# A one-layer language tower on eight cores: full products between the class rows' products, class rows on two queues, the last values and the output product in another order

## The chip, the cores and the metric

The kernel runs on all eight cores of one Trainium2 chip, in two dies of four. Each core computes one of eight batches; there is no exchange between them. The metric is the device time in microseconds (us) of the slowest core.

## The reference, cut to what matters

```
h   = embeddings[x] @ tok_kernel                                   # 256 tokens, 256 channels
h  += linear_attention(layernorm(h)) @ proj.T + bias               # 32 heads of 8
q, k, v = split(layernorm(h) @ W_qkv)                              # 16 heads of 16
sim = mean over heads of cos(q, q_guide);  pos = scaled sim > 0.9  # scaled by min and max over all 8 batches
logits = (q / 4) @ k.T
out[token] = softmax(logits over keys of the token's own class and the 5 first tokens) @ v
out[first 5 tokens] = half the sum of the results for both classes
h  += out @ W_proj + b_proj
```

The class (`pos`) of each token hides keys of the other class. Minimum and maximum of `sim` run over all batches, so each core computes `sim` of all eight batches, and the rest for its own batch alone.

## The kernel before, in words

Engines are programmed by hand: each has its own list of instructions in one block, and waits on semaphores that others raise (`wait_ge`). No scheduler orders anything: the order in which an engine's function is written is the order on the engine.

The first two thirds of the run go through the eight batches one after another (embeddings, linear attention, guide similarity). For the core's own batch, queries and keys of the softmax attention are kept as three bfloat16 parts each. DMAs stack the parts in `q_st` and `k_st`, with head and token in the free dimensions: 96 partitions of parts, then two class rows (partitions 96 and 97), then two rows for the maxima (98 and 99). A product over 98 rows gives logits that are already masked, one over 100 rows also has the query's maximum taken off.

The last third is the attention. Its steps, as TensorE (PE) issues them:

- Similarity's extrema and the class of each token (L1423 to L1435), with full products of a matrix of ones between them. `keep_warm` (L1049 to L1051) issues these: 128x128 float32 products into a bank that nobody reads. The trace shows two records for each.
- `classes`: ScalarE (ACT, L602) and VectorE (DVE, L960) write the class rows of head 0. SyncE (SP, L301 to L304) then copies them to the other 15 heads with two DMAs, one for `q_st`, one for `k_st`.
- Heads 0 to 3: `logits_of_parts` (L1301, 96 rows) for all four, then `classes_added` (L1308), which adds the class rows by a product over 2 rows. It reads head 0's class rows, so it need not wait for the two DMAs. Then `first_logits` (L1330, L1333) for the 5 first tokens.
- Heads 4 to 15: `logits_by_query`. Heads 4 to 7 take the same two steps, heads 8 to 15 one product over 98 rows (L1321), behind a wait on `class_in` (both DMAs). Each head's product is two instructions. DVE takes the largest logit of each query (`largest`, L967), which frees the bank.
- For each group of four heads: GpSimd (POOL; DVE for the last group) splits the maxima into two bfloat16 parts, PE turns them (`send_max`, L1349), ACT negates them (`minus_max`, L607), SP sends them into rows 98 and 99 of `q_st` (L309).
- `logits_by_key` (L1361, 100 rows) gives the logits with keys on partitions, ACT takes their exponentials (`exps`, L612), `weighted_values` (L1377) multiplies them with the values. `group_out` (L1018, DVE) copies a group's result to SBUF, `to_tokens` (L1390) turns it, `normalise` (L1000 to L1013, DVE) divides.
- Output: `turn_att` turns the attention's result (L1395). Its first half (heads 0 to 7) is split by DVE into two reduced-precision parts (L1027, L1029) and multiplied with the likewise split `w_fproj` (`first_out_product`, L1402, three products). The second half is copied by ACT (`save_att`) and multiplied in plain float32 (L1407). DVE adds the residual (L1037), SP stores.

Of the kernel before, what the change touches and what calls it, by code (L numbers as in the profile page):

```python
# [16 lines left out]
P = 128  # L17
# [16 lines left out]
def lm_tower(nc, x, embeddings, tok_kernel, tok_kernel_t, attn_qkv_t, attn_proj_bias, attn_proj_t, attn_bias,  # L34
# [25 lines left out]
    with ExitStack() as ctx:  # L60
# [59 lines left out]
        w_fproj = pair("w_fproj", [P, KC, C])  # L120
# [63 lines left out]
        att_t = pair("att_t", [P, S])  # L184
        att_last = loop_emb[:, 3 * C:3 * C + S]
# [3 lines left out]
        def sems(*names):  # L189
# [16 lines left out]
        projt_hi, projt_lo, fqkv_hi, fqkv_lo, fproj_hi, fproj_lo = sems(  # L206
            "projt_hi", "projt_lo", "fqkv_hi", "fqkv_lo", "fproj_hi", "fproj_lo")
# [29 lines left out]
        resid_ready, attt_tr, att_hi, att_split, out_mm, last_ready, out_stored = sems(  # L237
            "resid_ready", "attt_tr", "att_hi", "att_split", "out_mm", "last_ready", "out_stored")
# [27 lines left out]
        def _(sp):  # L266
# [51 lines left out]
        def _(pool):  # L318
# [54 lines left out]
            def second_of_ffn(i):  # L373
# [8 lines left out]
                else:  # L382
# [48 lines left out]
        def _(act):  # L431
# [75 lines left out]
            def own_batch(b):  # L507
# [108 lines left out]
            def save_att(n, bank, tokens):  # L616
                act.wait_ge(attt_tr, n + 2)
                nc.scalar.activation(att_last[:, tokens], ps[:, bank, tokens], ACT.Copy).then_inc(att_hi, 1)
# [13 lines left out]
            for h in range(8, FH):  # L632
                exps(h)
            for i, t in enumerate((1, 0)):
                save_att(i, BA1[i], slice(t * P, (t + 1) * P))

        @block.vector
        def _(dve):
# [377 lines left out]
            def group_out(g):  # L1016
# [7 lines left out]
            group_out(2)  # L1024

            dve.wait_ge(attt_tr, 1)
            nc.vector.tensor_copy(att_t[0][:, :], ps[:, BA0, 0:S]).then_inc(att_split, 1)  # L1027
            dve.wait_ge(att_split, 1)
            nc.vector.tensor_tensor(att_t[1][:, :], ps[:, BA0, 0:S], att_t[0][:, :].bitcast(F32),  # L1029
                                    ALU.subtract).then_inc(att_split, 1)  # L1030
            normalise(2, BT[2])
            group_out(3)
# [8 lines left out]
        def _(pe):  # L1041
# [5 lines left out]
            WARM_VALUES, WARM_SUM, WARM_CLASS, WARM_MAX = 4, 3, 3, 1  # L1047
# [264 lines left out]
            def logits_by_query(h):  # L1312
                pe.wait_ge(max_ready, turn_of(h - GH if h < GH + 3 else h - 3))
                if h < 2 * GH:
                    logits_of_parts(h)
                    classes_added(h)
                else:
                    if h == 2 * GH:
                        pe.wait_ge(class_in, 32)
                    for t in range(T):  # L1320
                        ins = mm(ps[:, unit_bank(h), t * S:(t + 1) * S], q_st[0:ROW_MAX, h, t * P:(t + 1) * P],  # L1321
                                 k_st[0:ROW_MAX, h, :], start=True, stop=True)
                    ins.then_inc(s1_mm, 1)
# [226 lines left out]
```

## Time and profile before

| what | value |
|---|---|
| runs | 120.94 us median of 3 (120.47 to 121.71) |
| profiled execution, its own time | 121.03 us |
| its span on the slowest core (core 7) | 119.1 us |
| spans of the eight cores | 115.6 to 119.1 us |
| busy PE, DVE, ACT, POOL | 112.8, 80.3, 59.2, 40.6 us |

All views are of that one execution. The span is counted from the first to the last instruction of a core; every position below is in us from the start of that core's span. In a timeline a row reads: start, length, engine, line, operation, output<-inputs, shapes, count; what stands in brackets is the idle time before it and who ended it. Lengths of pipelined matmuls contain the way through the array, so the next row starts before a row has ended: what a product costs on PE is the distance from start to start. "PEclk" is the granted clock of TensorE: 1.00 is 2.4 GHz, 0.50 is 1.2 GHz.

### The profile page before, as it was taken

The page shows a single profiled execution, that of the slowest core. Times are in us where ns is not written, and L with a number is a line of the kernel's source. Part 1 is how long each engine was busy: PE and PEld are TensorE (multiplying, and loading weights), DVE is VectorE, ACT ScalarE, POOL GpSimd, SP SyncE. Part 2 cuts the span into 40 slices and gives each one's busy share as a digit, 9 for nine tenths or more (in the row PEclk, how much of TensorE's full clock was granted, in tenths as well). Part 3 has the DMA queues.
Part 4 walks back from the last instruction along what each step waited for, and adds up shares of the span by engine and source line. Part 5 has one row for each costly group of instructions (what it writes and reads, how often), then busy time and mean ns, then how long its engine had stood idle before and what let it go on. Part 6 is the DMA issues. An engine that isn't in the chain of part 4 may idle for free.

```text
span 119.1 us, 2597 instructions; the slowest of 8 cores (115.6 to 119.1 us)
## 1 busy us (share of the span) xinstructions
PE 112.8 (95%) x979; PEld 89.1 (75%) x979; DVE 80.3 (67%) x267; ACT 59.2 (50%) x120; POOL 40.6 (34%) x61
## 2 busy tenths in 40 slices
PE   5999999999999999999999998999999999999981
PEld 5986787879989889999979897969773654244450
DVE  1436934775289999796698979887559758235742
ACT  1213186457249675672977767234611165567210
POOL 2787840188804967713447231002001101000000
PEclk9999999999999999999999999999999555569999
DMA  4793240561700100100056666640000000000002
GB/s 56 153 293 96 77 121 6 121 211 29 180 1 0 41 14 0 44 0 6 1 80 63 62 65 83 106 82 1 0 3 7 1 6 1 1 1 0 0 6 88
DMA packets 6966, 6.27 MB, mean 53 GB/s; under 512 B 815, under 2 KB 6186, under 8 KB 6954
## 3 DMA queue, kind: packets, MB, share of 16 engines
q1 hardware_dynamic: 5896, 4.66, 20.3%
q0 software_dynamic: 512, 1.05, 3.2%
q10 hardware_dynamic: 546, 0.39, 1.0%
q8 instruction: 8, 0.13, 0.5%
q14 instruction: 4, 0.03, 0.1%
HBM read 4.20 MB, written 0.26 MB: 38 GB/s over the span
## 4 chain that ended last, share of the span: by engine, by line
PE 88%; DVE 6%; ACT 2%; issue 2%; DVEq 0%
PE ps L1087 10%; PE ps L1153 8%; PE ps L1079 7%; PE ps L1051 7%; PE ps L1120 7%; PE ps L1361 6%; PE ps L1094 5%; PE ps L1377 5%; PE ps L1321 3%; PE ps L1128 2%; PE ps L1188 2%; PE ps L1109 2%; PE ps L1390 2%; PE ps L1301 2%; PE ps L1308 2%
## 5 line engine op out<-in xcount | busy, mean ns | idle before, releaser
L330 POOL DMA_INDIRECT emb<-in_embeddings,ids x16 | 15.4, 962 | 4.9 <-issue 2.9
L369 POOL TENSOR_TENSOR gq_part<-gq_part,gq_bias 128x544 f32<-128x544 f32 x6 | 8.2, 1362 | 17.7 <-ACT gq_part L488 17.6
L495 ACT ACTIVATE kv<-ps,rs 128x512 f32<-128x512 f32 x16 | 10.7, 687 | 3.8 <-PE ps L1087 3.4
L612 ACT ACTIVATE ex<-ps 128x512 f32<-128x512 f32 x16 | 9.0, 595 | 6.9 <-PE ps L1361 6.8
L967 DVE TENSOR_REDUCE mx<-ps 128x2 f32<-128x512 f32 x16 | 10.2, 685 | 2.6 <-PE ps L1321 1.8
L1051 PE MATMUL ps<-ones 128*128 128x128 f32 x54 | 10.4, 344 | 1.3 <-DVE kv L642 1.3
L1051 PEld LDWEIGHTS ps<-ones 128*128 128x128 f32 x54 | 9.4, 254 | 1.5 <-DVE kv L642 1.3
L1120 PE MATMUL ps<-vk,q_t 128*128 128x144 f32 x64 | 9.1, 286 | 0.0
L1120 PEld LDWEIGHTS ps<-vk,q_t 128*128 128x128 f32 x64 | 8.4, 190 | 0.0
L1361 PE MATMUL ps<-q_st,k_st 100*128 100x256 bf16 x32 | 8.0, 371 | 0.0
L1087 PE MATMUL ps<-qkv_emb_hi,emb_t_hi 128*128 128x512 f32 x16 | 7.1, 442 | 0.2 <-issue 0.2
L778 DVE TENSOR_SCALAR den<-ps,eps_sd 128x32 f32<-128x32 f32 x16 | 3.3, 247 | 5.8 <-PE ps L1120 5.1
L505 ACT ACTIVATE mix_t_hi<-ps 128x512 fp32r<-128x512 f32 x7 | 4.2, 598 | 5.2 <-PE ps L1128 3.9
L474 ACT ACTIVATE gq_sq<-gq 128x512 f32<-128x512 f32 x7 | 4.4, 629 | 4.2 <-DVE gq L720 4.2
L1361 PEld LDWEIGHTS ps<-q_st,k_st 100*128 100x128 bf16 x32 | 3.2, 121 | 4.4 <-issue 1.9
L1087 PE MATMUL ps<-qkv_emb_hi,emb_t_lo 128*128 128x512 f32 x16 | 6.3, 393 | 0.0
L1087 PE MATMUL ps<-qkv_emb_lo,emb_t_hi 128*128 128x512 f32 x16 | 6.3, 391 | 0.0
L426 POOL CAST mxs<-mx 128x8 bf16<-128x8 f32 x3 | 0.6, 189 | 15.8 <-DVE mx L967 15.8
L1377 PE MATMUL ps<-ex,v_st 128*32 128x261 f32 x64 | 5.9, 456 | 0.0
L1153 PE MATMUL ps<-gq_mix_hi,mix_t_hi 128*128 128x272 f32 x28 | 5.1, 303 | 0.6 <-ACT mix_t_hi L505 0.4
L790 DVE TENSOR_TENSOR mix<-ps,rden 128x256 f32<-128x256 f32 x14 | 5.3, 419 | 0.2
L1079 PE MATMUL ps<-gq_gram_hi,emb_t_hi 128*128 128x400 f32 (+1 forms) x16 | 5.3, 331 | 0.1
(252 smaller groups left out, 298.2 us busy)
## 6 DMA issues: line engine op xcount, KB each, us to landing
fqkv<-in_ffn_qkv SPq DMA_DIRECT2D x1, 768.0 KB
q_st<-qk_parts SPq DMA_DIRECT2D x12, 64.0 KB
k_st<-qk_parts SPq DMA_DIRECT2D x12, 64.0 KB
aqkv<-in_attn_qkv_t SPq DMA_DIRECT2D x1, 512.0 KB
aproj_b<-in_attn_proj_bias SPq DMA_DIRECT2D x1, 257.0 KB
fq<-in_ffn_qkv SPq DMA_DIRECT2D x1, 256.0 KB
aqkv<-in_attn_qkv_t ACTq DMA_DIRECT2D x1, 256.0 KB
emb<-in_embeddings,ids POOLq DMA_INDIRECT x16, 3.9
```

Of the source, the lines that this page charges most:

```text
L330: nc.gpsimd.indirect_dma_start(out=emb[:, n, :], out_offset=None, in_=embeddings, in_offset=bass.IndirectOffsetOnAxis(ap=ids[:, n:n + 1].b ...
L369: nc.gpsimd.tensor_tensor(gq_part[:, b % 3, :, :], gq_part[:, b % 3, :, :], gq_bias[:, :].unsqueeze(1).to_broadcast([P, T, GW]), ALU.add). ...
L495: nc.scalar.activation(kv[:, t, :, :, 0:QP].rearrange("p k j c -> p (k j) c"), ps[:, BK + t, :].rearrange("p (k c) -> p k c", c=QP), ACT.R ...
L612: nc.scalar.activation(ex[:, h // GH, h % GH, :, 0:S], ps[:, BL[h % 3], :].rearrange("p (t q) -> p t q", t=T), ACT.Exp).then_inc(ex_ready, 1)
L967: nc.vector.tensor_reduce(mx[:, g, j:T * GH:GH], ps[:, unit_bank(h), :].rearrange("p (t q) -> p t q", t=T), axis=AX.X, op=ALU.max).then_in ...
L1051: mm(ps[:, bank, 0:P], ones[:, :], ones[:, :], start=True, stop=True)
L1079: ins = mm(ps[:, BD + t, cols], emb_tile(b, t, e), gq_gram[w][:, cols], start=(e + w == 0), stop=(e == 1))
L1087: ins = mm(ps[:, BK + t, :], emb_tile(b, t, e), qkv_emb[w][:, C:3 * C], start=(e + w == 0), stop=(e == 1))
L1120: ins = mm(ps[:, BN + t, k * (P + AH):(k + 1) * (P + AH)], q1_t[:, k, t * P:(t + 1) * P], vk[:, k, :], start=True, stop=True)
L1153: ins = mm(ps[:, BD + t, 0:GW], mix_t[e][:, k, t * P:(t + 1) * P], gq_mix[w][:, k, :], start=(b > 0 and e + w + k == 0), stop=(e == 1 and ...
L1361: ins = mm(ps[:, BL[h % 3], t * S:(t + 1) * S], k_st[:, h, t * P:(t + 1) * P], q_st[:, h, :], start=True, stop=True)
L1377: ins = mm(ps[QP * j:QP * (j + 1), BPV[g], 0:NQ], v_st[:, t, GH * g + j, :], ex[:, g, j, t, :], start=(t == 0), stop=(t == T - 1))
```

## The change

1. **Class rows.** In `classes_added` for heads 1, 2 and 3, one full product of ones follows each head (`keep_warm(WARM_MAX if h else 0, ...)`). Three more (`WARM_STACK`) stand between `first_logits` and head 4.
2. **Two queues.** SP copies the class rows of `q_st`, ACT's own queue those of `k_st`.
3. **Heads 4 to 7** take one product over 98 rows like the later ones. The wait for both DMAs moves from head 8 to head 4. `send_max(0)` moves from behind head 6 to behind head 4, and single full products now stand behind heads 5, 7, 8, 9 and 10 (before: 8 and 9). On ACT the exponential of the first tokens goes ahead of `minus_max(0)`.
4. **Last group.** `weighted_values(3, 0)` goes ahead of `to_tokens(2)`, and ACT instead of DVE does `group_out(2)` and `group_out(3)`.
5. **Output product** in plain float32 throughout: `w_fproj`, its two conversions (ACT in batch 6, POOL after it) and DVE's split of `att_t` are gone; ACT copies the turned half.

In PE's list, around the class rows, before (L1301 parts, L1308 and L1333 class rows, L1330 first tokens' parts, L1349 maxima):

```order
L1301 MATMUL ps<-k_st,q_st 128x256 x8
L1308 MATMUL ps<-k_st,q_st 128x256 x8
L1330 MATMUL ps<-k_st,q_reg 32x256 x16
L1333 MATMUL ps<-k_st,q_reg 32x256 x4
L1301 MATMUL ps<-k_st,q_st 128x256 x2
L1308 MATMUL ps<-k_st,q_st 128x256 x2
L1301 MATMUL ps<-k_st,q_st 128x256 x2
L1308 MATMUL ps<-k_st,q_st 128x256 x2
L1301 MATMUL ps<-k_st,q_st 128x256 x2
L1308 MATMUL ps<-k_st,q_st 128x256 x2
L1349 MATMUL ps<-ident_bf,mxs 8x128 x2
```

The same place now (lines of the changed kernel: L1300 and L1321 are the class rows, L1043 the full products of ones, L1309 the 98-row product, L1337 the maxima):

```order
L1300 MATMUL ps<-k_st,q_st 128x256 x4
L1043 MATMUL ps<-ones 128x128
L1300 MATMUL ps<-k_st,q_st 128x256 x2
L1043 MATMUL ps<-ones 128x128
L1300 MATMUL ps<-k_st,q_st 128x256 x2
L1043 MATMUL ps<-ones 128x128
L1318 MATMUL ps<-k_st,q_reg 32x256 x16
L1321 MATMUL ps<-k_st,q_reg 32x256 x4
L1043 MATMUL ps<-ones 128x128 x3
L1309 MATMUL ps<-k_st,q_st 128x256 x2
L1337 MATMUL ps<-ident_bf,mxs 8x128 x2
```

Six full products came in ahead of head 4, the 2-row products of heads 4 to 7 went, and the first maxima are turned two heads earlier.

In PE's list at the end, before, from the second half of group 2's values (L1377 values, L1395 turned result, L1390 `to_tokens`, L1402 and L1407 output product):

```order
L1377 MATMUL ps<-ex,v_st 32x261 x4
L1395 MATMUL ps<-ident,emb 128x128 x2
L1390 MATMUL ps<-ident,gq_part 128x128 x2
L1390 MATMUL ps<-ident,gq_part 5x128
L1377 MATMUL ps<-ex,v_st 32x261 x8
L1402 MATMUL ps<-w_fproj_hi,att_t_hi 128x256
L1402 MATMUL ps<-w_fproj_lo,att_t_hi 128x256
L1402 MATMUL ps<-w_fproj_hi,att_t_lo 128x256
L1390 MATMUL ps<-ident,gq_part 128x128 x2
L1390 MATMUL ps<-ident,gq_part 5x128
```

The same place now (L1365 values, L1384 turned result, L1379 `to_tokens`, L1391 output product):

```order
L1365 MATMUL ps<-ex,v_st 32x261 x4
L1384 MATMUL ps<-ident,emb 128x128 x2
L1365 MATMUL ps<-ex,v_st 32x261 x4
L1379 MATMUL ps<-ident,gq_part 128x128 x2
L1379 MATMUL ps<-ident,gq_part 5x128
L1365 MATMUL ps<-ex,v_st 32x261 x4
L1391 MATMUL ps<-fproj,emb 128x256
L1379 MATMUL ps<-ident,gq_part 128x128 x2
L1379 MATMUL ps<-ident,gq_part 5x128
```

Half of the last group's values moved ahead of `to_tokens(2)`, and one float32 product stands for three.

The diff, cut to its core:

```diff
             sp.wait_ge(class_put, 2)
-            for st in (q_st, k_st):
-                src = st[ROW_CLASS:ROW_MAX, 0:1, 0:S].to_broadcast([2, FH - 1, S])
-                sp.dma_start(st[ROW_CLASS:ROW_MAX, 1:FH, 0:S], src).then_inc(class_in, 16)
+            sp.dma_start(q_st[ROW_CLASS:ROW_MAX, 1:FH, 0:S],
+                         q_st[ROW_CLASS:ROW_MAX, 0:1, 0:S].to_broadcast([2, FH - 1, S])).then_inc(class_in, 16)
...
-            pool.wait_ge(fproj_hi, 1)
-            nc.gpsimd.tensor_tensor(w_fproj[1][:, :, :], fproj[:, :, :], w_fproj[0][:, :, :].bitcast(F32),
-                                    ALU.subtract).then_inc(fproj_lo, 1)
...
-                if b == 6:
-                    act.wait_ge(fproj_in, 16)
-                    nc.scalar.activation(w_fproj[0][:, :, :], fproj[:, :, :], ACT.Copy).then_inc(fproj_hi, 1)
...
+            act.wait_ge(class_put, 2)
+            act.dma_start(k_st[ROW_CLASS:ROW_MAX, 1:FH, 0:S],
+                          k_st[ROW_CLASS:ROW_MAX, 0:1, 0:S].to_broadcast([2, FH - 1, S])).then_inc(class_in, 16)
...
+            def group_out(g):
+                act.wait_ge(pv_mm, g + 1)
+                nc.scalar.activation(pv[:, g, :], ps[:, BPV[g], 0:NQ], ACT.Copy).then_inc(pv_last, 1)
...
-            minus_max(0)
             act.wait_ge(max_ready, GH + 1)
             nc.scalar.activation(ex_reg[:, :], ps[:, BR, 0:S], ACT.Exp, bias=less_reg[:, 0:1]).then_inc(exr_ready, 1)
+            minus_max(0)
             exps(0)
...
+            group_out(2)
+            save_att(1, BA0, 0, slice(0, S))
+            group_out(3)
             for i, t in enumerate((1, 0)):
-                save_att(i, BA1[i], slice(t * P, (t + 1) * P))
+                save_att(2 + i, BA1[i], 1, slice(t * P, (t + 1) * P))
...
             def logits_by_query(h):
                 pe.wait_ge(max_ready, turn_of(h - GH if h < GH + 3 else h - 3))
-                if h < 2 * GH:
-                    logits_of_parts(h)
-                    classes_added(h)
-                else:
-                    if h == 2 * GH:
-                        pe.wait_ge(class_in, 32)
+                if h == GH:
+                    pe.wait_ge(class_in, 32)
...
             for h in range(GH):
                 classes_added(h)
+                keep_warm(WARM_MAX if h else 0, BL[0])
             pe.wait_ge(qx_ready, NG)
             first_logits()
+            keep_warm(WARM_STACK, BL[0])
+
+            logits_by_query(4)
+            send_max(0)
+            logits_by_query(5)
+            keep_warm(WARM_MAX, BL[0])
+            logits_by_query(6)
+            turn_first_exps()
+            for h in range(7, 11):
                 logits_by_query(h)
+                keep_warm(WARM_MAX, BL[0])
...
             turn_att(BA0, 0, range(T))
+            weighted_values(3, 0)
             to_tokens(2, BT[2])
-            for t in range(T):
-                weighted_values(3, t)
-            pe.wait_ge(fproj_lo, 1)
-            pe.wait_ge(att_split, 2)
-            first_out_product(1)
+            weighted_values(3, 1)
+            pe.wait_ge(fproj_in, 16)
+            pe.wait_ge(att_saved, 1)
+            out_product(1, 0)
             to_tokens(3, BT[3])
-            first_out_product(0)
+            out_product(0, 0)
```

## Rows read from the trace of the kernel before

**Rows 1.** The page: granted clock in 40 slices of 2.98 us, in tenths.

```profile
PEclk9999999999999999999999999999999555569999
```

**Rows 2.** Spans and mean granted clock, one core of each kind.

```profile
core 1: 115.6 us, clock 0.966
core 7: 119.1 us, clock 0.943
```

**Rows 3.** Busy time by stretch, core 7: stretch, PE, PEld, DVE, ACT, POOL, PEclk, DMA, GB/s.

```profile
84.00:86.00 2.00, 1.78 (x12) 1.53 (x13) 0.90 (x7) 1.24 (x2) 0.00 (x0) 1.00 0.00 0
88.00:90.00 2.00, 2.00 (x31) 1.17 (x30) 1.61 (x3) 0.00 (x0) 0.00 (x0) 1.00 0.06 11
92.00:94.00 2.00, 1.81 (x10) 1.11 (x9) 1.40 (x5) 0.80 (x2) 0.00 (x0) 0.58 0.01 2
```

**Rows 4.** Timeline of PE on core 7, class stage and after.

```profile
85.81 0.94 PE L1051 MATMUL ps<-ones 128*128 128x128 f32 x6
86.67 0.38 PE L1435 MATMUL ps<-ident_bf,pos 128*2 128x128 bf16 x4
86.99 1.05 PE L1301 MATMUL ps<-k_st,q_st 96*128 96x256 bf16 x8
87.97 1.04 PE L1308 MATMUL ps<-k_st,q_st 2*128 2x256 bf16 x8
88.94 0.62 PE L1330 MATMUL ps<-k_st,q_reg 96*32 96x256 bf16 x16
...
89.71 0.39 PE L1301 MATMUL ps<-k_st,q_st 96*128 96x256 bf16 x2
90.03 0.39 PE L1308 MATMUL ps<-k_st,q_st 2*128 2x256 bf16 x2
...
93.78 0.63 PE L1051 MATMUL ps<-ones 128*128 128x128 f32 x2
94.21 0.64 PE L1321 MATMUL ps<-k_st,q_st 98*128 98x256 bf16 x2
...
102.73 0.38 PE L1349 MATMUL ps<-ident_bf,mxs 128*8 128x128 bf16 x2
```

**Rows 5.** Timeline of DVE on core 7, maxima of heads 0 to 6.

```profile
88.39 2.48 DVE L967 TENSOR_REDUCE mx<-ps 128x2 f32<-128x512 f32 x4 [0.81 <-PE ps L1308]
...
91.13 1.88 DVE L967 TENSOR_REDUCE mx<-ps 128x2 f32<-128x512 f32 x3
```

**Rows 6.** Timeline of PE on core 1.

```profile
85.98 1.05 PE L1301 MATMUL ps<-k_st,q_st 96*128 96x256 bf16 x8
...
95.61 0.38 PE L1349 MATMUL ps<-ident_bf,mxs 128*8 128x128 bf16 x2
...
98.48 0.39 PE L1361 MATMUL ps<-q_st,k_st 100*128 100x256 bf16 x2
98.71 0.38 PE L1321 MATMUL ps<-k_st,q_st 98*128 98x256 bf16 x2
...
100.67 0.28 PE L1349 MATMUL ps<-ident_bf,mxs 128*8 128x128 bf16 x2 [0.45 <-DVE mxs L990]
```

**Rows 7.** Timeline of DVE on core 1, copies of the first exponentials, heads 11 to 15.

```profile
92.73 0.39 DVE L980 COPY ex<-ps 128x80 f32<-128x80 f32 x2 [0.74 <-PE ps L1340]
...
96.99 3.22 DVE L967 TENSOR_REDUCE mx<-ps 128x2 f32<-128x512 f32 x5 [1.43 <-PE ps L1321]
```

**Rows 8.** First stretch on core 7 without the class rows' DMAs (columns as in Rows 3).

```profile
90.50:91.00 0.50, 0.50 (x5) 0.11 (x3) 0.50 (x2) 0.00 (x0) 0.06 (x1) 1.00 0.00 0
```

**Rows 9.** Chain that ended last, core 7, start, length, what.

```profile
110.76 0.44 DVE gq_part L1018
...
111.25 0.55 PE ps L1390 x3
...
112.82 0.55 PE ps L1402 x3
...
113.37 0.56 PE ps L1390 x3
```

More of the change, by code:

```diff
@@ L119, in lm_tower @@
         w_fqkv = pair("w_fqkv", [P, KC, 3 * C])
-        w_fproj = pair("w_fproj", [P, KC, C])
         ids = sb("ids", [P, NB * T], I32)
@@ L183, in lm_tower @@
         attx = loop_emb[0:REG, T * C:(T + 1) * C].rearrange("p (h d) -> p h d", h=FH)
-        att_t = pair("att_t", [P, S])
-        att_last = loop_emb[:, 3 * C:3 * C + S]
+        att_t = loop_emb[:, 6 * C:6 * C + KC * S].rearrange("p (k t) -> p k t", k=KC)
         resid = sb("resid", [P, T, C])
@@ L614, in exps, with save_att @@
                                      ACT.Exp).then_inc(ex_ready, 1)
-            def save_att(n, bank, tokens):
-                act.wait_ge(attt_tr, n + 2)
-                nc.scalar.activation(att_last[:, tokens], ps[:, bank, tokens], ACT.Copy).then_inc(att_hi, 1)
-            minus_max(0)
+            def group_out(g):
+                act.wait_ge(pv_mm, g + 1)
+                nc.scalar.activation(pv[:, g, :], ps[:, BPV[g], 0:NQ], ACT.Copy).then_inc(pv_last, 1)
+            def save_att(n, bank, k, tokens):
+                act.wait_ge(attt_tr, n)
+                nc.scalar.activation(att_t[:, k, tokens], ps[:, bank, tokens], ACT.Copy).then_inc(att_saved, 1)
             act.wait_ge(max_ready, GH + 1)
             nc.scalar.activation(ex_reg[:, :], ps[:, BR, 0:S], ACT.Exp, bias=less_reg[:, 0:1]).then_inc(exr_ready, 1)
+            minus_max(0)
             exps(0)
@@ L1046, in _ @@
             WARM_TOK, WARM_GRAM, WARM_FOLD, WARM_EMB = 6, 2, 5, 2
-            WARM_VALUES, WARM_SUM, WARM_CLASS, WARM_MAX = 4, 3, 3, 1
+            WARM_VALUES, WARM_SUM, WARM_CLASS, WARM_MAX, WARM_STACK = 4, 3, 3, 1, 3
             def keep_warm(n, bank):
@@ L1313, in logits_by_query @@
                 pe.wait_ge(max_ready, turn_of(h - GH if h < GH + 3 else h - 3))
-                if h < 2 * GH:
-                    logits_of_parts(h)
-                    classes_added(h)
-                else:
-                    if h == 2 * GH:
-                        pe.wait_ge(class_in, 32)
-                    for t in range(T):
-                        ins = mm(ps[:, unit_bank(h), t * S:(t + 1) * S], q_st[0:ROW_MAX, h, t * P:(t + 1) * P],
-                                 k_st[0:ROW_MAX, h, :], start=True, stop=True)
-                    ins.then_inc(s1_mm, 1)
+                if h == GH:
+                    pe.wait_ge(class_in, 32)
+                for t in range(T):
+                    ins = mm(ps[:, unit_bank(h), t * S:(t + 1) * S], q_st[0:ROW_MAX, h, t * P:(t + 1) * P],
+                             k_st[0:ROW_MAX, h, :], start=True, stop=True)
+                ins.then_inc(s1_mm, 1)
             def first_logits():
@@ L1398, in turn_att, with out_product @@
                 ins.then_inc(attt_tr, 1)
-            def first_out_product(t):
-                for e, w in (HI_HI, HI_LO, LO_HI):
-                    mm(ps[:, BO[t], 0:C], att_t[e][:, t * P:(t + 1) * P], w_fproj[w][:, 0, :], start=(e + w == 0),
-                       stop=False)
-            def last_out_product(t):
-                return mm(ps[:, BO[t], 0:C], att_last[:, t * P:(t + 1) * P], fproj[:, 1, :], start=False, stop=True)
+            def out_product(t, k):
+                return mm(ps[:, BO[t], 0:C], att_t[:, k, t * P:(t + 1) * P], fproj[:, k, :], start=(k == 0),
+                          stop=(k == KC - 1))
             pe.wait_ge(q_ready, NB)
@@ L1507, in _ @@
             for i, t in enumerate((1, 0)):
-                pe.wait_ge(att_hi, 1 + i)
-                last_out_product(t).then_inc(out_mm, 1)
+                pe.wait_ge(att_saved, 2 + i)
+                out_product(t, 1).then_inc(out_mm, 1)
 def kernel(x, L0_tok_embeddings, L0_tok_project_kernel, L0_attn_qkv_weight, L0_attn_proj_weight,
```

28 lines of the change are left out of this document (6 added, 22 removed).

## The prediction

> **What bounds the kernel now.** The page first: PE is busy for 112.8 of 119.1 us, so PE's rate sets the time. But in the slices its granted clock is half in numbers 32 to 35 (92.3 to 104 us) and lies between in the next [rows 1]. Next the list of cores: they come in two kinds, 115.6 us at a mean clock of 0.966 and 119.1 us at 0.943 [rows 2]. By these means core 7 runs (1 − 0.943) × 2 × 119.1 = 13.6 us at 1.2 GHz, core 1 some 7.9. The slowest core sets the time.
>
> Then the stretches around the fall on core 7: clock 1.00 in 88 to 90, 0.58 in 92 to 94 [rows 3]. PE was busy for 2.00 of 2.00 us ahead of the fall, so it isn't idleness. The timeline says what it did [rows 4]: from 87.97 us products over 2 rows (L1308), then the first tokens' products of 32 columns (L1330), then products over 96 and over 2 rows in turn. Earlier, in 84 to 86, PE was even idle for 0.22 us, yet had full products of ones in between, and the clock stayed at 1.00 [rows 3, 4]. This is the reading on which the forecast rests: thin products let the clock fall, and full ones between them hold it.
>
> What a low clock costs: a pair of products starts 0.23 us after the one before on core 1 at 98.48 (high clock) [rows 6], a full product of ones takes 0.43 us on core 7 at 93.78 (low clock) [rows 4].
>
> **Points of reference.** I set zero at the first product of the parts, 86.99 us on core 7 [rows 4]. What is ahead of it keeps its place: the conversions of `w_fproj` that go there (one instruction on ACT, one on POOL) lie where PE is busy anyway, and I count them at nothing. From zero to the turn of the last maxima (L1349 at 102.73) are 15.7 us [rows 4], from there to the end of the span 119.1 − 102.7 = 16.4 us. On core 1, whose clock was back by then, that last piece takes 115.6 − 100.7 = 14.9 us [rows 2, 6]. The own time of the execution, 121.0 us, is 1.9 us above its span and 0.1 above the median of the runs.
>
> **The class rows, on PE, from zero.** Eight part products take 0.97 us, eight 2-row products 0.97 us [rows 4]. Added are three full products. Six records (three products) before L1435 take from 85.81 to 86.67, 0.86 us [rows 4]. Each change between forms costs too: a 2-row pair takes 0.24 us in the row of eight, but 0.32 among others (89.71 to 90.03) [rows 4], so 0.08 for each of five changes, 0.4 us. The first tokens' products take 0.77 us (88.94 to 89.71) [rows 4]. Three more full products are 0.86 us. Sum: 0.97 + 0.97 + 0.86 + 0.4 + 0.77 + 0.86 = 4.8 us, where head 4 began at 2.7 us before. Its pair takes 0.3, and DVE sees it some 0.1 us later: 5.2 us. Now it sees head 4 at 91.13 − 86.99 = 4.1 us [rows 5]. So DVE starts head 4 about 1.1 us later than before. That is the price.
>
> **The two queues.** Head 4 now waits for both copies. They had landed by about 90.5 us, since in 90.5 to 91.0 the DMA share is 0.00 [rows 8]: 3.5 us from zero, and two queues won't make it later. PE wants them at 4.8 us. Cost nothing, with 1.3 us of cover; beyond that each us late is a us of the time.
>
> **Heads 4 to 15, on DVE.** If the clock holds, PE is no longer the bound up to the last maxima: it has 8 us of products for heads 4 to 15 and the first keys (pairs at 0.23, full ones at 0.29), DVE has more. Three heads take 1.9 us [rows 5], the two copies 0.4 [rows 7], of which I count 0.3, as instructions overlap at their ends: head 7 starts at 5.2 + 1.9 + 0.3 = 7.4 us. Nine heads follow: five take 3.22 us on core 1 [rows 7], so 0.64 each, 5.8 us: 13.2 us. Core 1 shows a wait of 1.43 us before head 11 [rows 7], when PE did the keys at the low clock. At the high one PE has two key pairs, one turn of maxima, one key pair and head 11's own pair between heads 10 and 11, and a full product: 4 × 0.23 + 0.3 + 0.3 = 1.5 us, started 1.3 us before DVE is done with head 10; I keep 0.2 us of wait. Then the last maxima are split, 0.5 us (heads done at 96.99 + 3.22 = 100.2, turned at 100.67 [rows 6, 7]): 13.2 + 0.2 + 0.5 = 13.9 us, against 15.7. The bounds: DVE gets head 4 as early as now and never waits, 12.6; the wait before head 11 stays at 1.4, 15.1.
>
> A second chain could stop it: maxima of group 1 turned, negated, sent, then used by the keys of head 4. On core 1 this took at most 98.48 − 95.61 = 2.9 us [rows 6]. Now it would have about 2.4 us of other work beside it; 0.4 us of PE's idle time is my estimate, and head 15 comes after it, just in time for DVE. I leave it at zero and in the range.
>
> **From the last maxima to the end.** 14.9 us as on core 1, all at the high clock, less what the new order at the end gives. In the chain PE ends the second group's values at 110.7, DVE copies until 111.20, PE turns them at 111.25, multiplies until 112.82, and turns the last group at 113.37, behind another copy [rows 9]. With half of the last values (0.5 us) and the turn of the first half (0.3) in the place of that wait, PE stands at 111.55, turns (0.55) to 112.1, multiplies (0.5) to 112.6; ACT copies the group by 113.1. The turn comes at 113.15 in place of 113.37: −0.2 us. ACT's copy for DVE's 0.44 I count as equal; ACT is idle there. The plain float32 product stands where three short ones took 0.55 [rows 9], before a wait: nothing. Bounds 0 and −0.5 (the whole wait).
>
> **Sum.** On core 7: 15.7 → 13.9 is −1.8; 16.4 → 14.7 is −1.7. Together −3.5: 121.0 − 3.5 = 117.5, and from the median 117.4 us. Bounds: 12.6 and −0.5 give −3.1 − 2.0, 115.9 us; 15.1 and 0 give −0.6 − 1.5, 118.9. Its own range, by what I find likely within, is 116.2 to 118.4.
>
> **The rivals.**
>
> *The clock falls all the same, and the full products are only work.* For it: PE was busy throughout and the clock fell [rows 3]; nothing in this trace holds full products next to 2-row ones in this very mixture. Against it: 84 to 86 us. Then PE is the bound: +6 full products at 0.29 and +3 at 0.43, +0.4 for changes, less four 2-row pairs of 0.32 and what these pairs' neighbours gain (4 × 0.1), less 0.2 at the end: 1.7 + 1.3 + 0.4 − 1.3 − 0.4 − 0.2 = +1.5 us, 122.5 us: slower. The two kinds of cores say from where it decides: 13.6 against 7.9 us of low clock go with 32.1 against 29.6 us from zero to the end, 0.44 us for each us. So 1.5 us are won back by 3.4 us less of low clock; the change is slower if the slowest core stays low for over 10 us. The Trainium skill leans this way: "TensorE: Matmul & The Clock Gate", Part 1, has the clock follow how busy PE has lately been and warns of idle gaps alone. By that rule a PE without gaps would not gain from filler products, and this rival would be the forecast; the fall behind a stretch that was busy for 2.00 of 2.00 us [rows 3] speaks against the rule, as far as busy time is meant.
>
> *The clock falls once, and comes back early on every core*, as now on core 1. Then the slowest core takes core 1's 115.6 − 86.0 = 29.6 us [rows 2, 6] from its own zero, so 87.0 + 29.6 + 1.9 = 118.5, plus 0.6 us, some half of the added work, less 0.2: 118.9 us. For it: the mixture of heads and keys after head 7 stays thin in part (maxima of 8 columns). Against it: on core 1 the clock was back and stayed with the same products.
>
> *The copies are late.* If ACT's queue starts slowly, head 4 waits. With a landing 1 us past the cover: 118.4 us. For it: a wait moved four heads forward; against it: 1.3 us of cover.
>
> **How the numbers follow.** Clock holds: 0.78, at 117.4 us. Falls with no use: 0.07, at 122.5. Falls once: 0.08, at 118.9. Copies late: 0.07, at 118.4. A measurement can tell about 1% (1.2 us) from no change. The range 116.2 to 119.2 us takes in the last two and some of their spread, and leaves out the slower rival and the ends of the bounds. Faster by over 1% (under 119.7) is the first, the third, the fourth less a little: 0.90; same 0.04; slower 0.06.
>
> **What would show each step.** Right: PEclk at full in all slices on every core; all eight spans within about 1.5 us, since the two kinds vanish; DVE takes head 4 about 5.2 us after the first part product, without an idle time of over 0.5 us from head 7 to head 15; the last maxima turn at 13.9 us; from there 14.7 us. Wrong: a slice of half clock in 90 to 106; PE idle before head 4 on `class_in`; DVE idle of over 1 us before head 11; an idle PE before the keys of head 4 that delays head 15.

## The result, and the profile after

The changed kernel takes 119.17 us (median of 4 runs, 118.56 to 119.49), the kernel before 120.88 us beside it (4 runs, 120.47 to 121.71). The ratio is 0.984, 95% interval 0.980 to 0.987. The profiled execution's own time is 119.01 us, its longest span 117.3 us (core 5), so 1.7 us lie outside the span. Medians here and below are over all executions, while a ratio compares fast runs alone, those within 1.5% of the fastest of their kernel and without one die slowed at a lower clock.

The page's row of granted clocks, which answers to [rows 1], and the list of cores, which answers to [rows 2]:

```profile
PEclk9999999999999999999999999999999679999997
```

```profile
core 0: 116.0 us, clock 0.981
core 1: 115.6 us, clock 1.000
core 2: 116.6 us, clock 0.980
core 3: 114.6 us, clock 1.000
core 4: 115.1 us, clock 0.993
core 5: 117.3 us, clock 0.979
core 6: 115.8 us, clock 0.978
core 7: 117.0 us, clock 1.000
```

Before, four slices lay at half clock and a fifth between. Now two slices lie between. So the low clock is shorter, but it hasn't gone. Four cores (0, 2, 5, 6) lie near 0.98. Core 4's 0.993 comes from the end of its span, from about 113.6 us on, when PE has no more work. Core 7 is the second slowest although its clock never fell.

Busy time by stretch on core 5, which answers to [rows 3] (stretch, PE, PEld, DVE, ACT, POOL, PEclk, DMA, GB/s):

```profile
88.00:90.00 2.00, 2.00 (x15) 1.18 (x14) 1.19 (x3) 0.13 (x1) 0.00 (x0) 1.00 0.03 5
...
91.50:92.00 0.50, 0.50 (x9) 0.36 (x6) 0.14 (x1) 0.00 (x0) 0.39 (x2) 0.86 0.00 0
92.00:94.00 2.00, 2.00 (x11) 1.31 (x11) 0.52 (x2) 0.47 (x1) 0.00 (x0) 0.50 0.03 8
```

PE was busy all the time again when the clock fell. The timeline of PE says what runs slowly; it answers to [rows 4]. First core 5, where the clock fell at about 91.9 us:

```profile
87.56 1.05 PE L1293 MATMUL ps<-k_st,q_st 96*128 96x256 bf16 x8
...
91.74 1.56 PE L1043 MATMUL ps<-ones 128*128 128x128 f32 x6
93.09 0.63 PE L1309 MATMUL ps<-k_st,q_st 98*128 98x256 bf16 x2
```

Then core 4, where it held:

```profile
86.79 1.05 PE L1293 MATMUL ps<-k_st,q_st 96*128 96x256 bf16 x8
...
90.96 0.94 PE L1043 MATMUL ps<-ones 128*128 128x128 f32 x6
91.74 0.38 PE L1309 MATMUL ps<-k_st,q_st 98*128 98x256 bf16 x2
...
100.38 0.28 PE L1337 MATMUL ps<-ident_bf,mxs 128*8 128x128 bf16 x2
...
109.45 0.55 PE L1379 MATMUL ps<-ident,gq_part 128*128 128x128 f32 x3
```

Both have the same list. Core 4 reaches head 4 (L1309) 91.74 − 86.79 = 4.95 us from zero, core 5 after 93.09 − 87.56 = 5.53 us, and from there its products are slow until the clock is back. DVE on core 4, which answers to [rows 5, 7]:

```profile
91.09 0.42 DVE L974 TENSOR_REDUCE less_reg<-ps 128x1 f32<-128x256 f32 x1 [0.41 <-PE ps L1321]
92.16 1.89 DVE L967 TENSOR_REDUCE mx<-ps 128x2 f32<-128x512 f32 x3 [0.65 <-PE ps L1309]
93.96 0.38 DVE L980 COPY ex<-ps 128x80 f32<-128x80 f32 x2
94.26 5.66 DVE L967 TENSOR_REDUCE mx<-ps 128x2 f32<-128x512 f32 x9
```

Nine heads in one row of 5.66 us: the wait of 1.43 us before head 11 [rows 7] is gone. On core 5 DVE waits for head 4 for 1.48 us:

```profile
93.77 0.69 DVE L967 TENSOR_REDUCE mx<-ps 128x2 f32<-128x512 f32 x1 [1.48 <-PE ps L1309]
```

In us, by the prediction's own points:

| core | zero | to the last maxima's turn | from there to the end | clock fell |
|---|---|---|---|---|
| before, 7 | 86.99 | 15.74 | 16.35 | yes, and back late |
| before, 1 | 85.98 | 14.69 | 14.94 | yes, and back early |
| after, 4 | 86.79 | 13.59 | 14.74 | no |
| after, 7 | 88.62 | 13.59 | 14.77 | no |
| after, 5 | 87.56 | 14.92 | 14.78 | yes, for about 3.4 us |

### The profile page after: what moved, and what is told of

Read it like the earlier page. It is cut to its first block, busy times and chain, and to the rows that moved or that the text cites. A ratio compares the mean times of both kernels' runs of the same rounds, so it can differ in the third digit from the quotient of the medians.

```text
span 117.3 us, 2610 instructions; the slowest of 8 cores (114.6 to 117.3 us)
## 1 busy us (share of the span) xinstructions
PE 110.3 (94%) x987; PEld 88.9 (76%) x987; DVE 78.9 (67%) x263; ACT 59.3 (51%) x122; POOL 39.8 (34%) x60
## 4 chain that ended last, share of the span: by engine, by line
PE 79%; DVE 9%; DMA 6%; issue 2%; ACT 1%; SPq 0%; DVEq 0%
PE ps L1079 10%; PE ps L1145 8%; PE ps L1071 7%; PE ps L1112 7%; DMA aqkv<-in_attn_qkv_t 6%; PE ps L1086 5%; PE ps L1043 5%; DVE mx L967 4%; PE ps L1365 3%; PE ps L1349 3%; PE ps L1120 2%; PE ps L1180 2%; PE ps L1101 2%; PE ps L1309 2%; PE ps L1203 2%
## 5 line engine op out<-in xcount | busy, mean ns | idle before, releaser
L326 POOL DMA_INDIRECT emb<-in_embeddings,ids x16 | 15.9, 994 | 5.7 <-issue 2.7
L1043 PE MATMUL ps<-ones 128*128 128x128 f32 x72 | 14.0, 333 | 1.3 <-DVE kv L642 1.3
L1043 PEld LDWEIGHTS ps<-ones 128*128 128x128 f32 x72 | 11.8, 236 | 2.2 <-DVE kv L642 1.3
L412 POOL COPY q_reg<-q_st 96x20 bf16<-96x20 bf16 x4 | 0.6, 198 | 15.3 <-DMA k_st<-qk_parts 15.3
L1349 PE MATMUL ps<-q_st,k_st 100*128 100x256 bf16 x32 | 5.5, 275 | 0.1
L1309 PE MATMUL ps<-k_st,q_st 98*128 98x256 bf16 x24 | 5.2, 309 | 0.3
```

Source lines behind the costliest of these rows:

```text
L326: nc.gpsimd.indirect_dma_start(out=emb[:, n, :], out_offset=None, in_=embeddings, in_offset=bass.IndirectOffsetOnAxis(ap=ids[:, n:n + 1].b ...
L1043: mm(ps[:, bank, 0:P], ones[:, :], ones[:, :], start=True, stop=True)
L1349: ins = mm(ps[:, BL[h % 3], t * S:(t + 1) * S], k_st[:, h, t * P:(t + 1) * P], q_st[:, h, :], start=True, stop=True)
```

## The experiments

Each kernel is timed against the kernel before on the same chip. There were three chips: e1 to e4, e5 to e8, and e9 to e12 share one each, so times are compared within a group, and ratios across. The ratios are rough: most have an interval of 1.5 to 4% in width. What a step costs is therefore read from the traces, as the time from zero. A "core-execution" is one core in one execution. One with a mean clock under 0.99 counts as a fall. The highest mean that counts is 0.986, the lowest that doesn't 0.992; where such a core has a trace, as core 4 above with 0.993, its clock is low at the end of the span alone.

### One part of the change at a time

**The end alone** (`e4_tail_only`): parts 4 and 5 of the change.

```diff
+            weighted_values(3, 0)
             to_tokens(2, BT[2])
-            for t in range(T):
-                weighted_values(3, t)
...
+            weighted_values(3, 1)
...
+            out_product(1, 0)
```

> The kernel before with parts 4 and 5 of the change alone (last group's values ahead, copies on ACT, plain float32 output product, no conversions of w_fproj). By the sum: 0.2 us less from the last maxima to the end, nothing anywhere else; the clock falls on all eight cores as before; time 120.7 us. Rival D (the conversions of w_fproj were in the way in the batches' stage): the first part product also comes 0.5 us earlier, time 120.2 us.

It took 120.29 us (120.0 to 121.22), beside 121.16 for before. Before's runs there range from 118.96 to 127.9 us, so the 0.9 us between the medians settle nothing, and the trace decides. The clock fell on all 8 cores in each execution. The seven cores whose clock was back by the last maxima need 14.75 to 14.78 us from there, where before took 14.91 on core 4 and 14.94 on core 1. So the end is worth 0.15 to 0.2 us. In the changed kernel the turn of the last group (L1379 on core 4) starts 109.45 − 100.38 = 9.07 us behind the turn of the last maxima. In the kernel before, on core 1, it was 109.90 − 100.67 = 9.23 us [rows 6]:

```profile
109.90 0.55 PE L1390 MATMUL ps<-ident,gq_part 128*128 128x128 f32 x3
```

**Heads 4 to 7 in one step, alone** (`e7_one_step`):

```diff
-                if h < 2 * GH:
-                    logits_of_parts(h)
-                    classes_added(h)
-                else:
-                    if h == 2 * GH:
-                        pe.wait_ge(class_in, 32)
+                if h == GH:
+                    pe.wait_ge(class_in, 32)
```

> The kernel before with heads 4 to 7 in one product over 98 rows alone (the wait for the copies moves to head 4, the order stays, no full product is added, both copies on SP). Theory A2: the clock still falls on all eight cores, but comes back after 3.4 or 6.8 us on each, as it does in the changed kernel without full products; 28.8 us (short fall) to 29.9 us from the first part product to the end; time 118.3 to 119.3 us: nearly all that the whole change brings. Rival E: falls as long as before, 13.7 us on some cores, time 120.5 us or more.

120.9 us (119.47 to 121.03), ratio 0.992 (0.983 to 1.002). The expectation missed: it had the falls short and the time at 118.3 to 119.3 us. Every core falls in every execution, and in the profile the clock stays low for 6.8 us or more on each. A wait appears on PE ahead of head 4, here on core 1:

```profile
90.55 0.81 PE L1317 MATMUL ps<-k_st,q_st 98*128 98x256 bf16 x6 [1.10 <-DVE mx L967]
```

The row names DVE's maxima, the last event before it. But head 4 waits for head 0's maximum alone, the first of DVE's row of four, and for the copies of the class rows. So it is the copies that PE waits for, until 90.55 − 86.65 = 3.9 us from zero. On core 2 the row itself names the copy:

```profile
90.58 1.23 PE L1317 MATMUL ps<-k_st,q_st 98*128 98x256 bf16 x5 [1.28 <-DMA k_st<-k_st]
```

**The full products of the class stage, alone** (`e5_full_only`): the kernel before with the six products, heads 4 to 7 in two steps.

```diff
                 classes_added(h)
+                keep_warm(WARM_MAX if h else 0, BL[0])
...
             first_logits()
+            keep_warm(WARM_STACK, BL[0])
```

> The kernel before with the six full products ahead of head 4 alone; heads 4 to 7 still take 96-row and 2-row products in turn. Theory A2 (each part takes away some of the thin stretch; no single part is enough): the clock still falls on most cores, later or for a shorter time than in the kernel before, some core at 13.7 us of low clock; DVE gets head 4 about 0.9 us later; 29.5 us from the first part product to the end with one short fall, 32 us with a long one; time 119.5 to 121.5 us, no better than before. Rival E (the full products were what shortened the falls in the changed kernel): four cores at most fall, for 3.4 us, time 118.8 us.

121.98 us (120.0 to 122.54), ratio 0.996 (0.983 to 1.008). Of 32 core-executions 18 had a fall. In its profile:

```profile
core 2: 119.4 us, clock 0.950
core 3: 117.3 us, clock 0.985
core 4: 116.4 us, clock 1.000
core 5: 119.8 us, clock 0.957
```

The full products hold the clock on more cores, and where they don't they are only work: core 5 took 104.83 − 86.35 = 18.48 us to the last maxima, core 4 14.81. On core 5 the clock fell while the three full products behind the first tokens' ran, and stayed low for about 10.2 us, with the 96-row and 2-row products of heads 4 to 7 at half speed behind them:

```profile
90.53 1.57 PE L1051 MATMUL ps<-ones 128*128 128x128 f32 x6
91.89 0.64 PE L1301 MATMUL ps<-k_st,q_st 96*128 96x256 bf16 x2
92.46 0.60 PE L1308 MATMUL ps<-k_st,q_st 2*128 2x256 bf16 x2
```

On core 3 the clock held until all 2-row products of heads 4 to 7 were through and fell only then, for about 3.4 us:

```profile
94.00:95.00 1.00, 0.68 (x6) 0.41 (x5) 0.06 (x1) 0.45 (x1) 0.00 (x0) 0.88 0.00 0
```

**All of the change but the six full products** (`e1_no_full`):

```diff
                 classes_added(h)
-                keep_warm(WARM_MAX if h else 0, BL[0])
...
             first_logits()
-            keep_warm(WARM_STACK, BL[0])
```

> The changed kernel without the six full products ahead of head 4 (three between the class rows' products, three behind the first tokens' products); those behind heads 5, 7, 8, 9 and 10 stay. Theory A (thin products let the clock fall, full ones between them hold it): PEclk falls on all eight cores within some 6 us of the first part product, where the changed kernel has it on four; time 119.5 to 121 us. Rival B (the full products do nothing; what helped is that the 2-row products of heads 4 to 7 went): at most four cores fall, DVE gets head 4 about 0.9 us earlier, the piece from the first part product to the end is 27.6 us where the clock stays up, and the time is 118.3 us.

118.14 us (117.37 to 119.14), ratio 0.984 (0.965 to 1.003). The clock fell in 30 of 32 core-executions, as theory A had it. But the time is rival B's, no longer than the changed kernel's. (The falls don't tell thin products from idle time: PE also stands idle here for 1.24 to 1.42 us before head 4.) In its profile six cores need 28.63 to 28.73 us from zero to the end, and the two whose clock was low for longer, 29.7 and 29.9; the changed kernel's held cores need 28.34 to 28.40, its fallen ones 29.44 to 29.70. Two rows of core 1 say where the six products went:

```profile
90.82 0.38 PE L1309 MATMUL ps<-k_st,q_st 98*128 98x256 bf16 x2 [1.29 <-DMA k_st<-k_st]
```

```profile
91.24 0.69 DVE L967 TENSOR_REDUCE mx<-ps 128x2 f32<-128x512 f32 x1 [0.28 <-PE ps L1309]
```

Without them DVE has head 4 91.24 − 86.74 = 4.5 us from zero, not 5.4. It would have it earlier still if PE didn't wait for the copies. In the changed kernel a short fall costs 1.1 to 1.3 us (14.69 to 14.92 against 13.59 us to the last maxima). So a core that falls briefly without the six products ends only 0.3 us behind one that holds with them, and 0.8 to 1.0 us ahead of one that falls with them.

### Is the held clock a matter of luck?

**The changed kernel again** (`e10_changed_again`), beside the next ones, without an edit. (The expectation speaks of seven executions; there were four.)

> The changed kernel again, timed beside the next three on one chip. Theory A (the held clock is a matter of each core's luck here): in its seven executions so far with a clock listed for every core the clock fell on none to four of the eight cores; again some executions have no fall, some have one to four, the median lies at 118.3 to 119.4 us and the phase is 28.4 us on held cores, 29.4 to 29.7 on the others. Rival B (the four falls of its first profile were an accident of that chip): no core falls in any execution, 117.4 us.

118.01 us (117.19 to 118.99), ratio 0.981 (0.972 to 0.990): theory A's picture, 0.3 us under the median that it gave. Its six executions had falls on 3, 2, 0, 2, 1 and 0 cores, the first four 4, 0, 2 and 1: together 15 of 80 core-executions, and only three executions of ten in which all eight cores held. The held cores of its profile need 28.34 to 28.37 us, the others 29.39 to 29.76. One of the two executions without a fall took 117.19 us, the fastest; the other took 118.99, the slowest of the six, with one core's span at 117.2 and the others' at 114.5 to 115.8 us.

**Two full products after each class head** (`e2_two_each`):

```diff
-                keep_warm(WARM_MAX if h else 0, BL[0])
+                keep_warm(2, BL[0])
```

> The changed kernel with two full products behind the class rows' product of each of heads 0 to 3 (eight in place of three). Theory A: no core falls, PEclk 1.00 on all eight between 80 and 110 us. Price: five products of 0.29 us more ahead of head 4, so 28.4 + 1.5 = 29.9 us from the first part product to the end on every core, time 119 to 120 us. Rival B (full products do not matter): again three to five cores fall, and the slowest is at 31 us from the first part product, time 120.5 to 121.5 us.

118.88 us (118.61 to 120.69), ratio 0.993 (0.988 to 0.999). No fall in 80 core-executions. From zero to the end every core needs 29.75 to 29.78 us. So more full products do hold the clock, and they cost every core as much as a fall costs in the changed kernel (29.44 to 29.70).

### One queue or two?

**Both copies on SyncE** (`e6_one_queue`, and the same kernel once more beside the changed one, `e11_one_queue_again`):

```diff
-            sp.dma_start(q_st[ROW_CLASS:ROW_MAX, 1:FH, 0:S],
...
+            for st in (q_st, k_st):
+                src = st[ROW_CLASS:ROW_MAX, 0:1, 0:S].to_broadcast([2, FH - 1, S])
+                sp.dma_start(st[ROW_CLASS:ROW_MAX, 1:FH, 0:S], src).then_inc(class_in, 16)
...
-            act.dma_start(k_st[ROW_CLASS:ROW_MAX, 1:FH, 0:S],
```

> The changed kernel with both copies of the class rows on SP. The sum has the second queue at nothing: the copies land within 0.3 us of where they do on two queues, PE does not wait for them before head 4, the piece from the first part product is 28.4 us where the clock stays up; time 118.5 to 119.5 us. Rival F (two queues do land earlier and head 4 needed it): head 4 starts over 0.3 us later, time 0.3 to 0.6 us longer.

> The changed kernel with both copies of the class rows on SyncE's queue. Theory A (the two copies share DMA engines, so a second queue brings nothing; PE reaches head 4 after both have landed either way): within 0.3% of the changed kernel beside it, falls on as many cores. Rival B (ScalarE's queue disturbs something, since the first one-queue run was 0.8 us faster than the changed kernel on another chip): 0.5 us or more faster than the changed kernel beside it.

118.35 us (117.27 to 119.42), ratio 0.972 (0.964 to 0.981), and 118.52 us (117.58 to 118.63), ratio 0.985 (0.977 to 0.992). The first looked like a gain over the changed kernel; side by side with it (118.01 us) there is none, and none in falls: 12 of 80 against 15 of 80. There one queue is 0.5 us slower by the medians, 0.4% where at most 0.3% was expected, but the two ranges overlap, and in all three profiles a core whose clock holds starts head 4 4.95 us from zero. These runs tell no gain of the second queue.

### Class rows by full-depth products

If thin products let the clock fall, the thing to mend is the product. The 2-row product reads partitions 96 and 97. A second tile `q_cls` holds the class rows there and zeros in partitions 0 to 95, so a product over 98 rows gives the same sum.

**Padded class rows** (`e3_padded`): no full products between the heads, three behind the first tokens'. The copy of `q_st`'s class rows now comes from `q_cls` and fills all 16 heads.

```diff
-                    ins = mm(ps[:, unit_bank(h), t * S:(t + 1) * S], q_st[ROW_CLASS:ROW_MAX, 0, t * P:(t + 1) * P],
-                             k_st[ROW_CLASS:ROW_MAX, 0, :], start=False, stop=(t == T - 1))
+                    ins = mm(ps[:, unit_bank(h), t * S:(t + 1) * S], q_cls[0:ROW_MAX, t * P:(t + 1) * P],
+                             k_st[0:ROW_MAX, 0, :], start=False, stop=(t == T - 1))
...
-                keep_warm(WARM_MAX if h else 0, BL[0])
```

> The changed kernel with the class rows of heads 0 to 3 added by products over 98 rows (the stationary side has zeros in rows 0 to 95, so the result is the same) and without the three full products between them; the three behind the first tokens' products stay. Theory A as 'a product over 98 rows is as good as a full one': no core falls, DVE gets head 4 about 0.9 us earlier (no full products and no changes of form in the way), 27.6 us from the first part product to the end, time 117.0 to 118.2 us. Rival C (only full products of ones hold the clock, rows of zeros count for nothing): the clock falls on more than four cores, time 119.5 to 121 us.

116.49 us (116.39 to 117.08), ratio 0.974 (0.956 to 0.992). No fall in 32 core-executions, all eight clocks of the profile at 1.000, 27.5 to 27.9 us from zero. The time is 0.5 us under the 117.0 that theory A gave as its lower end. Eight products over 98 rows take as long as eight over 2 rows, 0.97 us from start to start:

```profile
86.85 1.05 PE L1294 MATMUL ps<-k_st,q_st 96*128 96x256 bf16 x8
87.73 1.04 PE L1301 MATMUL ps<-k_st,q_cls 98*128 98x256 bf16 x8
88.70 0.62 PE L1319 MATMUL ps<-k_st,q_reg 96*32 96x256 bf16 x16
...
91.14 0.38 PE L1310 MATMUL ps<-k_st,q_st 98*128 98x256 bf16 x2 [0.73 <-DMA k_st<-k_st]
```

Now PE does wait for the copies before head 4, for 0.73 us, with the clock at 1.00:

```profile
88.00:90.00 2.00, 2.00 (x32) 1.41 (x30) 1.85 (x4) 0.00 (x0) 0.00 (x0) 1.00 0.07 10
90.00:92.00 2.00, 1.27 (x12) 0.77 (x11) 1.42 (x4) 0.72 (x2) 0.39 (x2) 1.00 0.04 5
92.00:94.00 2.00, 2.00 (x19) 1.75 (x17) 2.00 (x6) 0.13 (x1) 0.00 (x0) 1.00 0.04 10
```

**Heads 4 to 7 copied first** (`e8_split_copy`): three copies on each queue instead of one, head 4 waits for the first alone.

```diff
+            for heads, landed in (((GH, 2 * GH), class_in), ((2 * GH, FH), class_rest), ((0, GH), class_rest)):
+                sp.dma_start(q_st[ROW_CLASS:ROW_MAX, heads[0]:heads[1], 0:S],
```

> As the kernel with 98-row class products (three full products behind the first tokens' products), with the class rows of heads 4 to 7 in a first, smaller pair of copies and those of the other heads behind them, head 8 waiting for these. There PE sat idle for 0.73 us before head 4 and DVE for 0.58. Theory: head 4's rows land about 1 us earlier, DVE gets head 4 without waiting, all eight cores at full clock, 27.0 to 27.4 us from the first part product to the end, time 116.0 us. Rival G (a copy's time is mostly fixed, so a smaller one lands hardly earlier, and four more issues hold ACT and SP up): within 0.2 us of that kernel, 116.5 us.

116.34 us (116.1 to 116.46), ratio 0.958 (0.952 to 0.964). The wait before head 4 is gone (core 2: head 4 at 89.93, 3.39 us from zero), but the next one stands right behind, before the turn of the first maxima:

```profile
89.93 0.38 PE L1316 MATMUL ps<-k_st,q_st 98*128 98x256 bf16 x2
90.92 0.28 PE L1344 MATMUL ps<-ident_bf,mxs 128*8 128x128 bf16 x2 [0.61 <-POOL mxs L423]
```

So the last maxima turn 12.65 us from zero in place of 12.71 to 12.93, and the end comes at 27.4 to 27.6 in place of 27.5 to 27.9. That is nearer to rival G (116.5 us) than to the 116.0 us of the theory.

**The padded kernel with one queue** (`e9_padded_one_queue`), where the queue lies on the path:

```diff
-            act.dma_start(k_st[ROW_CLASS:ROW_MAX, 1:FH, 0:S],
+            sp.dma_start(k_st[ROW_CLASS:ROW_MAX, 1:FH, 0:S],
```

> The padded class rows (98-row products with zeros, three full products after the first tokens' products), both copies on SyncE's queue. Here PE does wait for the copies, so the queue matters if it ever does. Theory A (copies in series on the same DMA engines; one queue landed at 3.76 us from zero before, two at 4.0 to 4.15): the wait before head 4 is 0.3 to 0.7 us, no longer than with two queues, time 116.3 to 116.6 us. Rival B (two queues overlap their fixed parts): the wait grows to over 1.0 us, time 116.9 to 117.3 us.

116.64 us (116.46 to 118.28), ratio 0.970 (0.961 to 0.979). No fall in 48 core-executions. The wait is 0.45 to 0.64 us, as theory A had it. On core 5 PE gets head 4 91.09 − 87.08 = 4.0 us from zero, on one queue:

```profile
91.09 0.38 PE L1308 MATMUL ps<-k_st,q_st 98*128 98x256 bf16 x2 [0.45 <-DMA k_st<-k_st]
```

**Padded, without any full product up to head 5** (`e12_padded_bare`):

```diff
-            keep_warm(WARM_STACK, BL[0])
```

> Padded class rows and no full product at all from the first part product up to head 5. Theory A (98-row products alone hold the clock; head 4 waits for the copies in any case): no fall on any core, the wait before head 4 grows by the 0.86 us that leave, 1.3 to 1.6 us, time unchanged, 116.3 to 116.6 us. Rival B (the first tokens' 32-column products and the wait behind them let the clock fall once no full product stands there): falls on some cores, 117.3 to 118.5 us.

117.72 us (117.46 to 120.38), ratio 0.980 (0.972 to 0.988). The clock fell in 37 of 48 core-executions. Core 2 in its profile, PE and then the stretches:

```profile
91.09 0.38 PE L1310 MATMUL ps<-k_st,q_st 98*128 98x256 bf16 x2 [1.57 <-DVE less_reg L975]
...
92.67 0.63 PE L1310 MATMUL ps<-k_st,q_st 98*128 98x256 bf16 x2
```

```profile
90.00:92.00 2.00, 0.91 (x8) 0.60 (x9) 1.45 (x4) 0.76 (x2) 0.39 (x2) 1.00 0.03 5
92.00:94.00 2.00, 2.00 (x14) 1.71 (x13) 2.00 (x6) 0.09 (x1) 0.00 (x0) 0.58 0.04 10
```

Theory A falls: 98-row products alone don't hold the clock here. The three full products stood where PE would otherwise wait for the copies, and PE gets head 4 no later for them: 4.1 to 4.3 us from zero on the eight cores here, and on those of e3. They cost nothing and are worth 1.1 us (117.72 against 116.64, side by side; the two kernels differ in the queue too, for which the pair of kernels before shows no gain). Its core 1 held, with a wait of 1.38 us in the same place.

Falls in all executions, by kernel:

| kernel | full products in the class stage | class rows over | falls | us | ratio |
|---|---|---|---|---|---|
| before (31 executions) | 0 | 2 rows | 248 of 248 | 121 | 1 |
| e4_tail_only | 0 | 2 rows | 32 of 32 | 120.29 | none on record |
| e7_one_step | 0 | 2 rows | 32 of 32 | 120.9 | 0.992 |
| e1_no_full | 0 | 2 rows | 30 of 32 | 118.14 | 0.984 |
| e5_full_only | 3 + 3 | 2 rows | 18 of 32 | 121.98 | 0.996 |
| changed (10) | 3 + 3 | 2 rows | 15 of 80 | 119.17; 118.01 | 0.984; 0.981 |
| e6, e11, one queue | 3 + 3 | 2 rows | 12 of 80 | 118.35; 118.52 | 0.972; 0.985 |
| e2_two_each | 8 + 3 | 2 rows | 0 of 80 | 118.88 | 0.993 |
| e12_padded_bare | 0 | 98 rows | 37 of 48 | 117.72 | 0.980 |
| e3_padded | 0 + 3 | 98 rows | 0 of 32 | 116.49 | 0.974 |
| e8_split_copy | 0 + 3 | 98 rows | 0 of 32 | 116.34 | 0.958 |
| e9, one queue | 0 + 3 | 98 rows | 0 of 48 | 116.64 | 0.970 |

## Why the prediction came out as it did

The direction was right, and so was what the forecast said of a core whose clock holds. The size was not: 117.4 us predicted, 119.17 measured, half of the gain that was forecast, at the upper edge of the range. That it still lies inside is luck. The range was widened for a fall on all cores that ends early and for late copies, and neither is what happened.

- **The held phase.** Forecast 13.9 us to the last maxima and 14.7 from there, measured 13.59 and 14.74 on core 4. DVE got head 4 at 5.2 us in the forecast, at 92.16 − 86.79 = 5.4 us in the trace; the wait of 0.2 us before head 11 that I kept didn't come. Every core with a held clock shows 28.3 to 28.6 us, forecast 28.6.
- **The step that failed: "Clock holds: 0.78".** I took the clock as one thing for the whole chip, that holds or doesn't. It came out as eight draws per execution. Each core held in 65 of 80 cases, but all eight together in 3 of 10 executions, and the time is that of the slowest. The rivals had the fall as "all cores, no use" or "all cores, and back early"; the case that occurred, some cores and each briefly, wasn't among them. On core 5 the fall costs 14.92 − 13.59 = 1.3 us.
- **The start.** The forecast took zero at 87.0 us, from the slowest core of before. After the change zero lies between 86.13 (core 6) and 88.62 us (core 7), and a late core need not be a fallen one. This isn't the change: the kernel with the end alone has a core with zero at 88.17. The sum for core 5: zero 0.6 us later, 1.0 more to the last maxima, 0.1 more to the end, 0.2 less outside the span: 117.5 + 1.5 = 119.0 us. Core 7, by its start alone, would have set 118.7. So the forecast also had the spread of the starts at nothing. The four executions of the result show it too: the only one without a fall was the slowest, 119.49 us, with one core's span at 117.7 and the next at 116.0.
- **"Falls with no use".** The clock didn't behave so: the six products cut the falls from 30 of 32 to 15 of 80. Yet by the time they are close to useless, since they push head 4 back by 0.9 us on all cores, nearly what a short fall costs on one. With them 118.01 and 119.17, without them 118.14 us, on different chips, 0.981, 0.984 and 0.984 by ratio (the last with an interval of 0.965 to 1.003): no difference that these runs can tell. The forecast gave nearly the whole gain to the held clock, and that attribution was wrong.
- **Where the gain came from.** The kernel without the six products has as much of it as these runs can tell. Its falls last about 3.4 us on six cores, by (1 − 0.985) × 2 × 115.4, and 6.8 on two; those of the kernel before last 6.8 to 13.7 in its profile. How long the clock is low is what counts: in the kernel with the end alone two cores had a short fall too (mean clock 0.985) and need 28.4 to 28.5 us from zero, five with 6.8 us at the low clock 29.4 to 29.5, and one with 13.7 us 31.8. With heads 4 to 7 in one step alone the clock still stays low longer (0.943 on one core of its profile, 0.949 to 0.971 on the others), so, by elimination, the short falls come from what the one has and the other hasn't: full products behind heads 5, 7 and 10 as well, and the turn of the first maxima behind head 4 with ScalarE's first exponential ahead of its negation. (The end and the queue are tried apart, above.) No run parts these. The end gives 0.15 to 0.2 us, forecast 0.2.
- **The copies.** The cover was 0.7 to 0.9 us, not 1.3: PE would have had to wait until 4.0 to 4.2 us from zero (the eight cores of e1), and came at 4.95. I had taken the start of the first stretch with a DMA share of 0.00 [rows 8], 3.5 us from zero, for the landing; PE goes on half a microsecond later. The two queues gave nothing that shows, as costed. The Trainium skill, "DMA: Bandwidth & Descriptors", section "Issuing engines are not separate DMA queues", says that DMAs of all issuing engines run on the same 16 DMA engines. The runs agree: where head 4 waits for the copies, it starts 4.0 to 4.2 us from zero with one queue (e9) and 4.1 to 4.3 with two (e3, e12).
- **Thin products.** The reading of [rows 3, 4] was that products over few rows let the clock fall though PE is busy. The runs speak for it, but don't show it by itself. With 98 rows for 2 and only the three full products behind the first tokens', falls went from 15 of 80 to 0 of 112 (e3, e8, e9), with up to 0.73 us of idle PE added. But without any full product in the class stage the clock falls over either kind: in 30 of 32 core-executions with 2 rows (e1), in 37 of 48 with 98 (e12), and in both PE is idle for 1.2 to 1.6 us before head 4. No run has 2 rows with the three products behind the first tokens' alone. So it stays open how much is owed to the depth and how much to leaving out the full products between the heads. The rule that was weighed in the forecast, "TensorE: Matmul & The Clock Gate", Part 1 of the Trainium skill, has the clock follow how busy PE has been and warns of gaps. e12 against e3 and e9 agrees with it, a gap of 1.4 to 1.6 us against 0.5 to 0.7; the fall of core 5 behind a stretch busy for 2.00 of 2.00 us doesn't, as far as busy means that an instruction runs.

## What to carry to other kernels

Where the granted clock is what you are after, count how often it falls on each core over many executions: the slowest of eight cores sets the time, so a cure that works four times in five on each still fails in most executions (7 of 10 here). Before putting filler between thin products, ask whether the product itself can be made deep at the same cost, as here with zeros over 96 partitions. Put filler where the engine would wait anyway: there it was free. And price filler by when it makes the next engine start, not by whether its own engine has room.

## What the runs showed of the hardware that was not expected

- The same program on the same chip in one launch has cores whose clock falls and cores whose clock holds (15 falls in 80), with the same list of instructions: on cores 4 and 5 of the changed kernel PE had no idle time from 88 us up to the fall on core 5 at 91.9.
- A product over 98 rows costs the same as one over 2 rows (eight in 0.97 us in both). With 98 rows and three full products behind them no core fell (0 of 112), with 2 rows and six full products 15 of 80 did.
- Cores start the main work up to 2.5 us apart (zero from 86.13 to 88.62 us). Two rows of the changed kernel's waits, cores 7 and 3, show a part of it: DVE waits 1.3 us longer for the first weights.

```profile
DVE tok_half L645 <- DMA tok_t<-in_tok_kernel_t: 3.2, 1, 3.2
```

```profile
DVE tok_half L645 <- DMA tok_t<-in_tok_kernel_t: 1.9, 1, 1.9
```
